# Fifty row gathers per tile into ten accumulator rows, forty of them adding in the DMA

## The chip, the cores and the metric

One core of one Trainium2 chip runs the kernel. The metric is the device time of one execution in microseconds (us). Below, POOL is GpSimd, DVE is VectorE, ACT is ScalarE, PE is TensorE and SP is SyncE. Everything is float32 except the index lists, which are int32.

## What is computed

A recommendation head over B = 16384 items, in rows of D = 128. For every item a history of L = 50 indices is looked up in a table of 91718 rows (index 0 is padding and counts as nothing), and the mean of the rows found is one of six node features. A small graph attention, a squeeze gate, bilinear products of node pairs and a three-layer perceptron follow. Cut to what matters here:

```python
id_feat  = item_emb[item_id]
seq_emb  = item_emb[item_seq]                       # (B, 50, 128)
mask     = item_seq == 0
seq_emb  = jnp.where(mask[..., None], 0.0, seq_emb)
cnt      = jnp.clip(jnp.sum((~mask).astype(seq_emb.dtype), axis=1, keepdims=True), 1.0)
hist_feat = seq_emb.sum(1) / cnt                    # the sum that the change touches
x = jnp.stack([user_feat, like_feat, view_feat, id_feat, img_feat, hist_feat], axis=1)
# graph attention over the 6 nodes, gate, 15 bilinear pairs, MLP 2688 -> 512 -> 256 -> 1, sigmoid
```

## The kernel before

The 16384 items are 128 tiles of 128 items, one item in each partition. Two slots (`SLOTS = 2`, index `j`) of the input and gather buffers alternate. Every engine runs its own hand-written stream: `over_tiles` lays out the first two tiles, a loop `Fori` over 62 pairs of tiles, and the last two tiles. Engines meet only in semaphores, and there is no scheduler.

**POOL** does the gathers and nothing else. For a tile it waits on `ids_ready`, then issues 51 indirect DMAs from line 328, each of which fetches one table row of 512 bytes for each of the 128 partitions: one for the item's own row (into `mix[:, j, 3, 0, :]`), 42 (`FIRST_ROWS`) into `rows[:, j, 0..41, :]` on semaphore `rows_a_landed[j]`, and 8 into `rows[:, j, 42..49, :]` on `rows_b_landed[j]`. Nothing in the tile's list of 51 waits for anything but `ids_ready` at its head.

**DVE** sums the rows. `sum_first_rows` (line 502) waits for the first 42 and reduces them into `rows[:, j, 50, :]`. It is issued at the end of the preceding tile's work. At the head of the tile, line 518 waits for the last 8 and reduces those and the partial sum (9 rows) into `hist_sum`, line 521 scales it by `inv_count` into `mix[:, j, 5, 0, :]` (`hist_ready`), and PE's transpose on line 685 waits for that. The rest of the tile follows: scores, attention (the long products and sums of lines 552 and 559), gate, pairs (line 601), and `early` of the next tile (its image branch). In the middle, after line 559, `make_ids` (lines 425 to 437) prepares the indices for the tile after the next one in the same slot, replaces padding by the index of an added zero row, and raises `ids_ready`. That order also protects `rows` and `ids_use` of a slot from being overwritten too soon.

**PE** transposes and multiplies (`layer1` on line 660 is its largest part), **ACT** copies and evaluates functions, and **SP** loads indices, image rows and categories two tiles ahead.

Of the kernel before, what the change touches and what calls it, by code (L numbers as in the profile page):

```python
# [12 lines left out]
P = 128  # L13
NODES = 6
HEADS = 4
FIRST_ROWS = 42
LATE_FROM = 2
SLOTS = 2
LN_EPS = BN_EPS = 1e-5
# [2 lines left out]
def build_rec_head(nc, ids, item_mm, cates, item_emb, cate_emb, mm_w, mm_b, ln_g, ln_b, gnn_W, gnn_a,  # L22
# [3 lines left out]
    ALU, ACT, AX = mybir.AluOpType, mybir.ActivationFunctionType, mybir.AxisListType  # L26

    B, L = ids.shape[0], ids.shape[1] - 1
    ZERO_ROW = item_emb.shape[0] - 1
    D = item_emb.shape[1]  # L30
# [13 lines left out]
    with ctx:  # L44
        def sb(name, shape, dt=fp32):
            return ctx.enter_context(nc.sbuf_tensor(name, shape, dt))
# [4 lines left out]
        def sem(name):  # L51
            return ctx.enter_context(nc.semaphore(name))
# [29 lines left out]
        ids_use = sb("ids_use", [P, SLOTS, L + 1], int32)  # L82
# [2 lines left out]
        inv_count = sb("inv_count", [P, SLOTS, 1])  # L85
        mm_sb = sb("mm_sb", [P, SLOTS, D])
        cates_sb = sb("cates_sb", [CATES, SLOTS, 2, P], int32)
        rows = sb("rows", [P, SLOTS, L + 1, D])


        onehot = sb("onehot", [CATES, 2, P])
# [8 lines left out]
        hist_sum = sb("hist_sum", [P, D])  # L100
# [48 lines left out]
        mm_loaded = [sem(f"mm_loaded{j}") for j in range(SLOTS)]  # L149
        cates_loaded = [sem(f"cates_loaded{j}") for j in range(SLOTS)]  # L150
        id_row_landed = [sem(f"id_row_landed{j}") for j in range(SLOTS)]
        rows_a_landed = [sem(f"rows_a_landed{j}") for j in range(SLOTS)]
        rows_b_landed = [sem(f"rows_b_landed{j}") for j in range(SLOTS)]
        gathers_begun = sem("gathers_begun")
        loads_begun = sem("loads_begun")
        small_loaded = sem("small_loaded")
# [25 lines left out]
        cate_rows_copied = sem("cate_rows_copied")  # L182
        idimgT_ready = sem("idimgT_ready")
        idimgT_copied = sem("idimgT_copied")
        rows_a_summed = sem("rows_a_summed")
        rows_summed = sem("rows_summed")
        hist_ready = sem("hist_ready")
        histT_ready = sem("histT_ready")
# [44 lines left out]
        def value(eng, x):  # L233

            return x if isinstance(x, int) else eng.snap(x)

        def over_tiles(eng, tile):

            for j in range(SLOTS):
                tile(0, j, j == 0, False)  # L240
            with eng.Fori(1, LAST) as i:  # L241
                for j in range(SLOTS):
                    tile(i, j, False, False)
            for j in range(SLOTS):
                tile(LAST, j, False, True)
# [5 lines left out]
        def following(i, j):  # L251

            return (i, j + 1) if j + 1 < SLOTS else (i + 1, 0)
# [29 lines left out]
        @block.sync  # L283
        def _(sp):
            def load_ids(row, j):
                sp.dma_start(ids_raw[:, j, :], ids[bass.ds(row, P), :]).then_inc(ids_loaded[j], 16)

            def load_mm(row, j):
                sp.dma_start(mm_sb[:, j, :], item_mm[bass.ds(row, P), :]).then_inc(mm_loaded[j], 16)

            def load_cates(row, j):
                sp.dma_start(cates_sb[:, j, :, :],
                             cates[:, bass.ds(row, P)].partition_broadcast(CATES)).then_inc(cates_loaded[j], 16)

            for j in range(SLOTS):
                load_ids(j * P, j)
            for j in range(SLOTS):
                load_mm(j * P, j)
                load_cates(j * P, j)


            with sp.Fori(0, LAST) as i:
                for j in range(SLOTS):
                    n = value(sp, SLOTS * i + j + 1)
                    row = value(sp, (SLOTS * (i + 1) + j) * P)
                    sp.wait_ge(ids_ready, n)
                    sp.sem_inc(loads_begun, 1)
                    load_ids(row, j)
                    sp.wait_ge(mmT_ready, n)
                    sp.sem_inc(loads_begun, 1)  # L310
                    load_mm(row, j)
                    sp.wait_ge(onehot_ready, n)
                    sp.sem_inc(loads_begun, 1)
                    load_cates(row, j)
            sp.wait_ge(outT_ready, 1)
            sp.dma_start(out.rearrange("(t p) -> t p", p=P), outT[:]).then_inc(out_stored, 16)
            sp.wait_ge(out_stored, 16)

        @block.gpsimd
        def _(pool):  # L320
            nc.gpsimd.memset(ident[:], 0.0).then_inc(zeros_made, 1)
            pool.wait_ge(zeros_made, 1)
            nc.gpsimd.affine_select(out=ident[:], in_=ident[:], compare_op=ALU.not_equal, fill=1.0, base=0,
                                    pattern=[[-1, P]], channel_multiplier=1).then_inc(ident_made, 1)
            nc.gpsimd.iota(cate_no_i[:], pattern=[[0, 1]], base=0, channel_multiplier=1).then_inc(cate_no_made, 1)

            def gather(dst, j, column):
                return nc.gpsimd.indirect_dma_start(  # L328
                    out=dst, out_offset=None, in_=item_emb,
                    in_offset=bass.IndirectOffsetOnAxis(ap=ids_use[:, j, column:column + 1], axis=0))  # L330

            def tile(i, j, first, last):

                pool.wait_ge(ids_ready, value(pool, SLOTS * i + j + 1))  # L334
                pool.sem_inc(gathers_begun, 1)  # L335
                gather(mix[:, j, 3, 0, :], j, 0).then_inc(id_row_landed[j], 16)
                for k in range(FIRST_ROWS):
                    gather(rows[:, j, k, :], j, 1 + k).then_inc(rows_a_landed[j], 16)
                for k in range(FIRST_ROWS, L):
                    gather(rows[:, j, k, :], j, 1 + k).then_inc(rows_b_landed[j], 16)  # L340

            over_tiles(pool, tile)

# [76 lines left out]
        def _(dve):  # L420
# [57 lines left out]
            def early(i, j):  # L478

                n = value(dve, SLOTS * i + j + 1)  # L480
                loaded = value(dve, 16 * (i + 1))

                dve.wait_ge(y_ready, n)
                nc.vector.bn_stats(ln_stats[:], ps_y).then_inc(stats_ready, 1)
                dve.wait_ge(cates_loaded[j], loaded)
                dve.wait_ge(stats_ready, n)
                nc.vector.tensor_scalar(onehot[:], cates_sb[:, j, :, :], cate_no[:, 0:1], None, ALU.is_equal
                                        ).then_inc(onehot_ready, 1)
                nc.vector.bn_aggr(ln_mv[:], ln_stats[:]).then_inc(meanvar_ready, 1)
                dve.wait_ge(meanvar_ready, n)  # L490
                nc.vector.scalar_tensor_tensor(ps_y, ps_y, ln_mv[:, 0:1], lng_bc[:], ALU.subtract, ALU.mult
                                               ).then_inc(centred, 1)
                dve.wait_ge(std_ready, n)
                nc.vector.reciprocal(ln_rstd[:], ln_std[:]).then_inc(rstd_ready, 1)  # L494
                dve.wait_ge(centred, n)
                dve.wait_ge(rstd_ready, n)
                nc.vector.scalar_tensor_tensor(img_pre[:], ps_y, ln_rstd[:, 0:1], lnb_bc[:], ALU.mult, ALU.add
                                               ).then_inc(img_pre_ready, 1)

            def sum_first_rows(i, j):  # L500
                dve.wait_ge(rows_a_landed[j], value(dve, 16 * FIRST_ROWS * (i + 1)))
                nc.vector.tensor_reduce(rows[:, j, L, :], rows[:, j, 0:FIRST_ROWS, :].rearrange("p l d -> p d l"),  # L502
                                        AX.X, ALU.add).then_inc(rows_a_summed, 1)

            def score_last_layer(i, j):
                n = value(dve, SLOTS * i + j + 1)
                dve.wait_ge(h2_ready, n)
                nc.vector.tensor_tensor(h2w[:], ps_h2, w3_bc[:], ALU.mult).then_inc(h2_weighted, 1)
                dve.wait_ge(h2_weighted, n)
                t = value(dve, SLOTS * i + j)  # L510
                nc.vector.tensor_reduce(logits[:, bass.ds(t, 1)], h2w[:], AX.X, ALU.add).then_inc(logits_ready, 1)

            def tile(i, j, first, last):
                n = value(dve, SLOTS * i + j + 1)

                dve.wait_ge(rows_b_landed[j], value(dve, 16 * (L - FIRST_ROWS) * (i + 1)))
                dve.wait_ge(rows_a_summed, n)
                nc.vector.tensor_reduce(hist_sum[:], rows[:, j, FIRST_ROWS:L + 1, :].rearrange("p l d -> p d l"),  # L518
                                        AX.X, ALU.add).then_inc(rows_summed, 1)
                dve.wait_ge(rows_summed, n)  # L520
                nc.vector.tensor_scalar(mix[:, j, 5, 0, :], hist_sum[:], inv_count[:, j, 0:1], None, ALU.mult  # L521
# [83 lines left out]

                if not last or j + 1 < SLOTS:
                    early(*following(i, j))
                    sum_first_rows(*following(i, j))

            early(0, 0)  # L610
            sum_first_rows(0, 0)
            over_tiles(dve, tile)
            score_last_layer(LAST, SLOTS - 1)

# [167 lines left out]
```

## Time and profile before

| | |
|---|---|
| median of 2 runs | 8229.01 us (8227.64 to 8230.39) |
| span of the profiled execution | 8226.9 us |
| POOL busy | 6175.9 us, 75% of the span |
| DVE busy | 4705.8 us, 57% |
| PE busy (matmul) | 4678.6 us, 57% |
| ACT busy | 1713.5 us, 21% |
| DMA engines, queue of the gathers | 19.9% of 16 engines |

The page shows busy shares over the whole span, the costliest groups of instructions with the idle time just before them and what ended it, and the chain of work that ended last. Two things need care. A gather's row on POOL is the making of its DMA descriptors, and the data moves afterwards. And "issue" is time before an instruction in which the engine waited for nothing that the profile shows, so on POOL the busy share alone does not tell whether the engine has any room.

### The profile page before, as it was taken

Reading aid. Unit: us, or ns where it says so; the run is one execution under the profiler, and the core shown is the slowest. Engines: PE = TensorE matmul, PEld = TensorE weight load, DVE = VectorE, ACT = ScalarE, POOL = GpSimd, SP = SyncE. Lnnn points to the kernel's source line nnn. Section 1 sums busy time; section 2 is a strip of 40 time slices with the busy share of each in tenths; the row PEclk is TensorE's granted clock in tenths of the full one; section 3 lists DMA queues with packets and bytes.
Section 4 is the critical chain, followed back from the end, with each engine's and each line's share of the span. In section 5 each row is a group of like instructions: output and inputs, shape, how many; then the busy total and the mean of one; then the engine's idle time right before and its main releaser. Section 6 shows DMA issues by size and latency. Waiting matters only on the chain.

```text
span 8226.9 us, 48649 instructions
## 1 busy us (share of the span) xinstructions
PE 4678.6 (57%) x14593; PEld 2536.4 (31%) x14593; DVE 4705.8 (57%) x5398; ACT 1713.5 (21%) x2819; POOL 6175.9 (75%) x6535
## 2 busy tenths in 40 slices
PE   3556555555555555655555555555565555555565
PEld 2333333332333233332333233323333233323333
DVE  4555556555555555555655555555655565555555
ACT  1221212121222222121222122222222122212222
POOL 7777777777777777777777777777777777777775
PEclk8777777777777777777777777777777777777777
DMA  3222222222222222222222222222222222222221
GB/s 91 54 54 54 54 54 54 54 55 54 54 54 55 54 54 54 54 54 54 54 54 54 54 54 54 54 54 54 54 54 54 54 54 54 54 54 54 54 54 38
DMA packets 257025, 449.79 MB, mean 55 GB/s; under 512 B 127851, under 2 KB 149494, under 8 KB 257014
## 3 DMA queue, kind: packets, MB, share of 16 engines
q0 software_dynamic: 208896, 428.24, 19.9%
q1 hardware_dynamic: 41232, 13.26, 0.7%
q10 hardware_dynamic: 6886, 8.16, 0.3%
q8 instruction: 5, 0.08, 0.0%
q14 instruction: 6, 0.05, 0.0%
HBM read 449.15 MB, written 0.07 MB: 55 GB/s over the span
## 4 chain that ended last, share of the span: by engine, by line
POOL 74%; issue 25%; PE 0%; DVE 0%; POOLq 0%; ACT 0%; DMA 0%
POOL rows L328 73%; POOL mix L328 1%; PE ps_h L660 0%; DVE ps_gs L559 0%; POOLq L241 0%; DVE mix L552 0%; DMA rows<-in_item_emb,ids_use 0%; POOLq L335 0%; DVE hist_sum L518 0%; PE ps_gs L679 0%; POOLq L334 0%; DMA ids_raw<-in_ids 0%; PE ps_gs L697 0%; ACT L354 0%; POOLq L44 0%
## 5 line engine op out<-in xcount | busy, mean ns | idle before, releaser
L328 POOL DMA_INDIRECT rows<-in_item_emb,ids_use x6400 | 6054.1, 946 | 1950.3 <-issue 1950.3
L660 PE MATMUL ps_h<-w_sb,pairT 128*128 128x512 f32 x3840 | 2030.6, 672 | 7.3
L502 DVE TENSOR_REDUCE rows<-rows 128x128 f32<-128x5376 f32 x128 | 1168.1, 9126 | 1194.9 <-DMA rows<-in_item_emb,ids_use 1194.9
L685 PE MATMUL ps_x<-ident,mix 128*128 128x128 f32 x128 | 60.8, 475 | 2191.2 <-DVE mix L521 2191.2
L660 PE MATMUL ps_h<-w_sb,gT 128*128 128x512 f32 x1536 | 1018.6, 801 | 113.7 <-ACT gT L403 113.7
L660 PEld LDWEIGHTS ps_h<-w_sb,pairT 128*128 128x128 f32 x3840 | 781.1, 218 | 957.2 <-issue 844.0
L559 DVE TENSOR_REDUCE ps_gs<-mix 128x768 f32<-128x4608 f32 x128 | 1027.8, 8030 | 4.4
L685 PEld LDWEIGHTS ps_x<-ident,mix 128*128 128x128 f32 x128 | 23.3, 182 | 2203.0 <-DVE mix L521 2203.0
L697 PE MATMUL ps_gs<-ident,g 128*128 128x128 f32 x768 | 193.3, 423 | 720.5 <-DVE g L570 720.5
L390 ACT COPY xT<-ps_x 128x128 f32<-128x128 f32 x128 | 33.9, 265 | 2420.3 <-PE ps_x L685 2420.3
L552 DVE TENSOR_TENSOR mix<-att,ps_hp 128x3840 f32<-128x3840 f32 x128 | 531.6, 4153 | 4.4
L660 PEld LDWEIGHTS ps_h<-w_sb,gT 128*128 128x128 f32 x1536 | 356.7, 256 | 487.7 <-issue 322.8
L621 PE MATMUL ps_hp<-gnn_sb,xT 128*128 128x128 f32 x1280 | 402.5, 411 | 116.3 <-ACT xT L373 70.8
L601 DVE TENSOR_TENSOR pairT<-ps_hp,sT 128x640 f32<-128x640 f32 (+4 forms) x640 | 309.2, 550 | 240.1 <-PE ps_hp L711 240.1
L593 DVE COPY sT<-ps_gs 128x768 f32<-128x768 f32 x128 | 122.6, 958 | 553.8 <-PE ps_gs L704 553.8
L697 PEld LDWEIGHTS ps_gs<-ident,g 128*128 128x128 f32 x768 | 142.2, 215 | 827.1 <-DVE g L570 827.1
L361 ACT COPY mmT<-ps_x 128x128 f32<-128x128 f32 x128 | 33.9, 265 | 1472.7 <-PE ps_x L630 1472.7
L518 DVE TENSOR_REDUCE hist_sum<-rows 128x128 f32<-128x1152 f32 x128 | 266.8, 2085 | 116.9 <-DMA rows<-in_item_emb,ids_use 116.9
L354 ACT ACT_TABLE_LOAD x256 | 328.4, 1283 | 4.5
L621 PEld LDWEIGHTS ps_hp<-gnn_sb,xT 128*128 128x128 f32 x1280 | 268.3, 260 | 180.7 <-issue 97.7
L679 PE MATMUL ps_gs<-w_sb,h1T 128*128 128x256 f32 x1024 | 255.2, 392 | 86.4 <-ACT h1T L383 86.4
L494 DVE RECIPROCAL ln_rstd<-ln_std 128x1 f32<-128x1 f32 x128 | 21.0, 164 | 489.4 <-ACT ln_std L369 489.4
(108 smaller groups left out, 5143.4 us busy)
## 6 DMA issues: line engine op xcount, KB each, us to landing
rows<-in_item_emb,ids_use POOLq DMA_INDIRECT x6400, 2.5
mm_sb<-in_item_mm SPq DMA_DIRECT2D x128, 64.0 KB
w_sb<-in_mlp_w ACTq DMA_DIRECT2D x1, 5376.0 KB, 26.3
ids_raw<-in_ids SPq DMA_DIRECT2D x128, 25.5 KB
cates_sb<-in_cates SPq DMA_DIRECT2D x128, 11.0 KB
mix<-in_item_emb,ids_use POOLq DMA_INDIRECT x128, 2.5
w_sb<-in_mlp_w ACTq DMA_DIRECT2D x1, 512.0 KB
bi_sb<-in_bi_W ACTq DMA_DIRECT2D x1, 320.0 KB
```

Source lines behind the costliest of these rows:

```text
L328: return nc.gpsimd.indirect_dma_start(out=dst, out_offset=None, in_=item_emb, in_offset=bass.IndirectOffsetOnAxis(ap=ids_use[:, j, column: ...
L354: nc.scalar.activation(unused[:], ln_eps[:], function)
L502: nc.vector.tensor_reduce(rows[:, j, L, :], rows[:, j, 0:FIRST_ROWS, :].rearrange("p l d -> p d l"), AX.X, ALU.add).then_inc(rows_a_summed, 1)
L518: nc.vector.tensor_reduce(hist_sum[:], rows[:, j, FIRST_ROWS:L + 1, :].rearrange("p l d -> p d l"), AX.X, ALU.add).then_inc(rows_summed, 1)
L552: nc.vector.tensor_tensor(mix[:, j, :, 1:NODES, :].rearrange("p n m (h o) -> p n (m h) o", h=HEADS), att[:, :, 1:NODES, :].rearrange("p n ...
L559: nc.vector.tensor_reduce(v, mix[:, j, :, :, :].rearrange("p n m d -> p n d m"), AX.X, ALU.add).then_inc(v_ready, 1)
L593: nc.vector.tensor_copy(sT[:].rearrange("p n s -> p (n s)"), ps_gs[:, NODES * P:2 * NODES * P]).then_inc(sT_copied, 1)
L601: nc.vector.tensor_tensor(pairT[:, PAIR0[a]:PAIR0[a] + others, :], ps_hp[:, a * P:(a + 1) * P].unsqueeze(1).to_broadcast([P, others, P]), ...
L621: nc.tensor.matmul(ps_hp[:, m * D:(m + 1) * D], xT[:, m, :], gnn_sb[:].rearrange("p h o -> p (h o)"), start=True, stop=True)
L660: return nc.tensor.matmul(ps_h1[:], lhsT, w1_sb[:, k, :], start=False, stop=stop)
L679: step = nc.tensor.matmul(ps_h2, h1T[:, k, :], w2_sb[:, k, :], start=False, stop=k == H1 // P - 1)
L697: step = nc.tensor.transpose(ps_gs[:, k * P:(k + 1) * P], g[:, k, :], ident[:])
```

## The change

The buffer `rows` shrinks from 51 to 10 rows per slot (`SUMS = 10`), in two groups of five (`GROUP = 5`) with a semaphore each. The first turn of ten gathers of a tile writes the ten rows; turns two to five (forty gathers) add to them in the DMA (`compute_op` is an add). An adding gather must not start before the earlier gather into its row has landed, so POOL waits, ahead of each group of five from the second turn on, until that group's earlier gathers have landed: 8 waits per tile, each with a `sem_inc`. On DVE `sum_first_rows` is gone, and the reduce at the head of a tile takes the ten rows at once after waiting for both groups.

```diff
-FIRST_ROWS = 42
+SUMS = 10
+GROUP = 5
...
-        rows = sb("rows", [P, SLOTS, L + 1, D])
+        rows = sb("rows", [P, SLOTS, SUMS, D])
...
-            def gather(dst, j, column):
+            def gather(dst, j, column, op=ALU.bypass):
                 return nc.gpsimd.indirect_dma_start(
                     out=dst, out_offset=None, in_=item_emb,
-                    in_offset=bass.IndirectOffsetOnAxis(ap=ids_use[:, j, column:column + 1], axis=0))
+                    in_offset=bass.IndirectOffsetOnAxis(ap=ids_use[:, j, column:column + 1], axis=0), compute_op=op)
...
-                for k in range(FIRST_ROWS):
-                    gather(rows[:, j, k, :], j, 1 + k).then_inc(rows_a_landed[j], 16)
-                for k in range(FIRST_ROWS, L):
-                    gather(rows[:, j, k, :], j, 1 + k).then_inc(rows_b_landed[j], 16)
+                for turn in range(L // SUMS):
+                    for u in range(SUMS // GROUP):
+                        if turn:
+                            pool.wait_ge(group_landed[j][u], value(pool, 16 * L // 2 * i + 16 * GROUP * turn))
+                            pool.sem_inc(gathers_begun, 1)
+                        for a in range(u * GROUP, (u + 1) * GROUP):
+                            gather(rows[:, j, a, :], j, 1 + turn * SUMS + a, ALU.add if turn else ALU.bypass
+                                   ).then_inc(group_landed[j][u], 16)
...
-            def sum_first_rows(i, j):
-                dve.wait_ge(rows_a_landed[j], value(dve, 16 * FIRST_ROWS * (i + 1)))
-                nc.vector.tensor_reduce(rows[:, j, L, :], rows[:, j, 0:FIRST_ROWS, :].rearrange("p l d -> p d l"),
-                                        AX.X, ALU.add).then_inc(rows_a_summed, 1)
...
-                dve.wait_ge(rows_b_landed[j], value(dve, 16 * (L - FIRST_ROWS) * (i + 1)))
-                dve.wait_ge(rows_a_summed, n)
-                nc.vector.tensor_reduce(hist_sum[:], rows[:, j, FIRST_ROWS:L + 1, :].rearrange("p l d -> p d l"),
+                for u in range(SUMS // GROUP):
+                    dve.wait_ge(group_landed[j][u], value(dve, 16 * L // 2 * (i + 1)))
+                nc.vector.tensor_reduce(hist_sum[:], rows[:, j, :, :].rearrange("p l d -> p d l"),
                                         AX.X, ALU.add).then_inc(rows_summed, 1)
```

On POOL, in the first tile of the loop, `mix` being the item's own row, before:

```order
L328 DMA mix<-in_item_emb,ids_use 128x128 [waits ids_ready]
L328 DMA rows<-in_item_emb,ids_use 128x128 x50
L334 REGISTER_ALU
L328 DMA mix<-in_item_emb,ids_use 128x128 [waits ids_ready]
L328 DMA rows<-in_item_emb,ids_use 128x128 x50
L241 REGISTER_ALU
L241 COMPARE_AND_BRANCH
```

and the head of the same place after the change (the pattern goes on for two more turns):

```order
L327 DMA mix<-in_item_emb,ids_use 128x128 [waits ids_ready]
L327 DMA rows<-in_item_emb,ids_use 128x128 x10
L339 ISA
L327 DMA rows<-in_item_emb,ids_use 128x128 [waits group_landed0_0]
L327 DMA rows<-in_item_emb,ids_use 128x128 x4
L327 DMA rows<-in_item_emb,ids_use 128x128 [waits group_landed0_1]
L327 DMA rows<-in_item_emb,ids_use 128x128 x4
L339 REGISTER_ALU
L327 DMA rows<-in_item_emb,ids_use 128x128 [waits group_landed0_0]
L327 DMA rows<-in_item_emb,ids_use 128x128 x4
L327 DMA rows<-in_item_emb,ids_use 128x128 [waits group_landed0_1]
L327 DMA rows<-in_item_emb,ids_use 128x128 x4
```

The count of gathers is still 51 and their order is the same. One list of 50 without a wait is now ten free gathers and eight groups of five, each with a wait on its first gather.

On DVE, around the head of a tile (second tile of the loop), before:

```order
L497 SCALAR_TENSOR_TENSOR img_pre<-ps_x,ln_rstd,lnb_bc 128x128 [waits rstd_ready,centred]
L501 REGISTER_ALU
L502 TENSOR_REDUCE rows<-rows 128x128 [waits rows_a_landed1]
L518 TENSOR_REDUCE hist_sum<-rows 128x128 [waits rows_a_summed,rows_b_landed1]
L521 TENSOR_SCALAR mix<-hist_sum,inv_count 128x128 [waits rows_summed]
L526 COPY scores<-ps_hp 128x40 [waits hp_ready]
```

and after the change:

```order
L500 SCALAR_TENSOR_TENSOR img_pre<-ps_x,ln_rstd,lnb_bc 128x128 [waits rstd_ready,centred]
L516 TENSOR_REDUCE hist_sum<-rows 128x128 [waits group_landed1_1,group_landed1_0]
L519 TENSOR_SCALAR mix<-hist_sum,inv_count 128x128 [waits rows_summed]
L524 COPY scores<-ps_hp 128x40 [waits hp_ready]
L527 TENSOR_TENSOR e<-scores 128x144 [waits scores_copied]
```

The reduce of line 502 is gone, and the one that remains waits for the last gathers in both groups.

## Rows read from the trace of the kernel before

**Rows 1.** The page: busy us of each engine, share of the span, instructions.
```profile
span 8226.9 us, 48649 instructions
PE 4678.6 (57%) x14593; PEld 2536.4 (31%) x14593; DVE 4705.8 (57%) x5398; ACT 1713.5 (21%) x2819; POOL 6175.9 (75%) x6535
POOL 74%; issue 25%; PE 0%; DVE 0%; POOLq 0%; ACT 0%; DMA 0%
```

**Rows 2.** Waits of POOL: engine line waited for, us in total, times, longest us.
```profile
POOL rows L328 <- issue: 1950.3, 6400, 0.3
POOL mix L328 <- issue: 38.7, 127, 0.3
POOL mix L328 <- DVE inv_count L437: 2.7, 1, 2.7
```

**Rows 3.** Line 328 alone: durations, and DMA to landing.
```profile
L328 POOL DMA_INDIRECT rows<-in_item_emb,ids_use x6400: 940/944/11323, 5.7 to 8167.4; - x194
L328 POOL DMA_INDIRECT mix<-in_item_emb,ids_use x128: 940/944/1107, 4.3 to 8104.8; - x128
DMA to landing us min/median/max: 2.4/2.5/6.1
```

**Rows 4.** Timeline of POOL over one tile's end and the next one's start.
```profile
4027.16 0.94 POOL L328 DMA_INDIRECT rows<-in_item_emb,ids_use  x1 [0.31 <-issue]
4028.41 0.94 POOL L328 DMA_INDIRECT mix<-in_item_emb,ids_use  x1 [0.30 <-issue]
4029.66 0.95 POOL L328 DMA_INDIRECT rows<-in_item_emb,ids_use  x1 [0.30 <-issue]
...
4084.58 0.94 POOL L328 DMA_INDIRECT rows<-in_item_emb,ids_use  x1 [0.30 <-issue]
...
4090.82 0.95 POOL L328 DMA_INDIRECT rows<-in_item_emb,ids_use  x1 [0.30 <-issue]
4092.07 0.95 POOL L328 DMA_INDIRECT mix<-in_item_emb,ids_use  x1 [0.30 <-issue]
```

**Rows 5.** Timeline of DVE around the same heads of tiles.
```profile
4029.83 2.08 DVE L518 TENSOR_REDUCE hist_sum<-rows 128x128 f32<-128x1152 f32 x1 [1.03 <-DMA rows<-in_item_emb,ids_use]
...
4051.05 0.17 DVE L437 RECIPROCAL inv_count<-count 128x1 f32<-128x1 f32 x1
...
4083.37 9.12 DVE L502 TENSOR_REDUCE rows<-rows 128x128 f32<-128x5376 f32 x1 [9.26 <-DMA rows<-in_item_emb,ids_use]
```

**Rows 6.** The page, costliest groups: the two reduces and what PE waits for.
```profile
L502 DVE TENSOR_REDUCE rows<-rows 128x128 f32<-128x5376 f32 x128 | 1168.1, 9126 | 1194.9 <-DMA rows<-in_item_emb,ids_use 1194.9
L518 DVE TENSOR_REDUCE hist_sum<-rows 128x128 f32<-128x1152 f32 x128 | 266.8, 2085 | 116.9 <-DMA rows<-in_item_emb,ids_use 116.9
L685 PE MATMUL ps_x<-ident,mix 128*128 128x128 f32 x128 | 60.8, 475 | 2191.2 <-DVE mix L521 2191.2
```

**Rows 7.** POOL's other work, by line: xcount, busy us, mean ns, idle before.
```profile
L323 POOL TENSOR_SCALAR_AFFINE_SELECT ident<-ident 128x128 f32<-128x128 f32 x1 | 0.3, 283 | 0.2 <-POOL ident L321 0.2
L325 POOL IOTA cate_no_i<- 11x1 int32 x1 | 0.1, 118 | 0.0
L775 POOL MEMSET const-float32-1.0<- 128x1 f32 x1 | 0.1, 105 | 0.0
```

**Rows 8.** The page, DMA queue of the gathers: packets, MB, share of 16 engines.
```profile
q0 software_dynamic: 208896, 428.24, 19.9%
```

**Rows 9.** Timeline of the start and the end of the span, several engines.
```profile
4.25 1.11 POOL L328 DMA_INDIRECT mix<-in_item_emb,ids_use  x1 [2.68 <-DVE inv_count L437]
...
39.25 11.36 DVE L475 TENSOR_TENSOR w_sb<-w_sb,bn1g_bc 128x10752 f32<-128x10752 f32 x1 [12.76 <-DMA w_sb<-in_mlp_w]
...
8167.44 0.95 POOL L328 DMA_INDIRECT rows<-in_item_emb,ids_use  x1 [0.30 <-issue]
...
8224.97 0.36 SPq L316 DMA_DIRECT2D out_probs<-outT  x1
```

More of the change, by code:

```diff
@@ L151, in build_rec_head @@
         id_row_landed = [sem(f"id_row_landed{j}") for j in range(SLOTS)]
-        rows_a_landed = [sem(f"rows_a_landed{j}") for j in range(SLOTS)]
-        rows_b_landed = [sem(f"rows_b_landed{j}") for j in range(SLOTS)]
+        group_landed = [[sem(f"group_landed{j}_{u}") for u in range(SUMS // GROUP)] for j in range(SLOTS)]
         gathers_begun = sem("gathers_begun")
@@ L184, in build_rec_head @@
         idimgT_copied = sem("idimgT_copied")
-        rows_a_summed = sem("rows_a_summed")
         rows_summed = sem("rows_summed")
@@ L607, in tile @@
                     early(*following(i, j))
-                    sum_first_rows(*following(i, j))
             early(0, 0)
-            sum_first_rows(0, 0)
             over_tiles(dve, tile)
```

## The prediction

> **What bounds the kernel now.** I read the busy shares of the page first, then POOL's waits, then its timeline. The shares mislead: POOL is busy for 75% of the span, and DVE and PE for 57% each [rows 1]. But the chain that ended last is 74% POOL and 25% "issue" [rows 1], and POOL's waits show what that issue time is: about 0.3 us before each gather, never longer, 1950.3 us over 6400 gathers, and just one wait in the whole program for another engine, 2.7 us at the start [rows 2]. In the timeline a gather follows a gather every 1.25 us: 0.94 of descriptor making and 0.30 of gap [rows 4]. The first starts at 4.25 us and the last of the 6528 at 8167.44 us [rows 9], so the pitch is 8163.2 / 6527 = 1.2507 us, and a tile costs 51 x 1.2507 = 63.8 us. After the last gather 59.5 us are left (8226.9 - 8167.4), the last tile's own work. So the span is 4.25 us of start, 6527 pitches of POOL and a tail of 59.5 us. No other engine sets it: DVE waits 1194.9 us ahead of its first reduce and 116.9 ahead of the second, both for gathers, and PE waits 2191.2 us for the scaled sum [rows 6].
>
> Two facts matter later. The gather at the head of a tile carries a wait, an increment and register work, and its gap is the same 0.30 us as the others [rows 4]. And its wait was met long ago: the indices for the tile that starts at 4092.07 were ready at 4051.2 (the reciprocal at 4051.05) [rows 4, 5], 41 us ahead. DVE makes those indices in its work behind each sum, which the change moves only by the small terms below.
>
> **What the change removes.** The reduce of 42 rows, 128 times 9.126 us or 1168.1 us of DVE [rows 6]. It lies beside POOL's gathers, and what ended the idle time ahead of it was itself a gather's landing. The reduce ends (4083.37 + 9.12 = 4092.49) before the last gathers of the tile have landed [rows 5, 4]. Removing it takes nothing from the path. Could it slow the gathers that run beside it? Those at 4084.58 and 4090.82 took 0.94 and 0.95 us, the same as the median 0.944 [rows 3, 4]. So nothing comes back there either.
>
> The Trainium skill (SBUF — State Buffer, Who interferes with whom) says that on trn2 a `tensor_reduce` of DVE never contends with GpSimd for the port pair they share, while a `tensor_tensor` with both inputs in SBUF does. The trace agrees on both: the longest gather, 11323 ns [rows 3], is about as long as line 475's product of two SBUF operands, 11.36 us [rows 9], the only DVE instruction of that length. By that rule, too, the removed reduces give POOL nothing.
>
> **What it adds on DVE.** The remaining reduce takes 128x1280 instead of 128x1152 elements. The slope between the two reduces is (9126 - 2085) / (5376 - 1152) = 1.667 ns per element [rows 6], so 128 more cost 0.21 us and the instruction takes 2.30 us. It delays every tile's work behind the last gather by 0.21 us, which POOL doesn't see (41 us of slack), except in the last tile: +0.2 us on the tail.
>
> **What it adds on POOL: the waits.** Per tile 8 waits with 8 increments, 1024 in all. A group's last gather starts 6 pitches before the same group's next turn: the other group's five lie between. That is 6 x 1.25 = 7.5 us, and a gather lands 2.4 to 2.5 us after its issue, 6.1 us at worst [rows 3]. The nearest row to check on is the last gather of a tile, which starts at 4027.16 and releases the reduce at 4029.83, 2.67 us later [rows 4, 5]. The wait is met with 4.8 us to spare, and the head of a tile shows that a met wait costs no gap. Behind a waiting gather stand all later gathers of POOL, and for those DVE, PE and ACT wait in turn, so if that cover goes, each microsecond counts fully. I take 0; the upper bound is one more gap of 0.30 us for each wait, 307 us.
>
> **What it adds on POOL: the adding gathers.** 40 of 50, so 5120 in all. This is the term that decides, and the trace has no such instruction. Any extra time x in making one costs 5120x. Below: nothing extra, if POOL only marks its descriptors as adding. A gain I exclude, since the same 128 table rows go to the same 128 places and an add needs no less. Above: adding needs the old value, so each of the 128 elements has two sources and one destination instead of one and one. A plain gather has 0.946 us; some 0.11 us of it I take as the fixed start of any POOL instruction (the memset and iota of a few bytes take 105 and 118 ns [rows 7]), which leaves 0.84 us for 128 source and 128 destination descriptors. If source and destination sides are made side by side and the source side is the longer, twice the sources double it: x = 0.84. If they share the time evenly, half as many again: x = 0.42. If most of the 0.84 is fixed, only the bare making of 128 more counts; the nearest row is the affine select, which computes and writes 128 positions per partition in 283 - 118 = 165 ns [rows 7]: x = 0.17. I take the middle of the last two, x = 0.30 us: the affine select is the only row that prices a computed position, at little over a nanosecond, and an even split is the only one that needs no further assumption.
>
> The Trainium skill (Collectives: The Full Stack, The bandwidth ceiling) says that an add in the DMA engines needs two source reads and emits two read descriptors where a copy emits one. By it the source side has 256 descriptors for 128, which is the 0.17 to 0.84 us side of the bounds. No row here shows an adding DMA.
>
> **The sum**, against the profiled execution:
> - span before: 8226.9 us
> - waits: 0; removed reduce: 0; longer last reduce: +0.2 us
> - adding gathers: 5120 x 0.30 = +1536 us
> - span after: about 9763 us. The median of the runs is 2.1 us above the span, so 9765 us.
>
> A tile then has 11 x 1.25 + 40 x 1.55 = 75.8 us of POOL, DVE falls to about 4706 - 1168 + 27 = 3565 us busy, and both DVE and PE wait longer for the sum. Nothing else comes up to the path: with the gathers slower, the ids are ready earlier relative to their use and the waits between groups have 6 x 1.55 = 9.3 us.
>
> **Rivals.**
> 1. *An adding gather costs POOL the same.* Then the pitch stays 1.25 us, the removed reduce was covered, and the time is 8226.9 + 0.2 + 2.1 = 8229 us: no change. For it: the descriptor count that POOL must write may be nearly free beside a fixed part, and the trace can't tell, since every gather has the same 128 rows. It decides for "no change" as long as x stays under 2% of 8229, 165 us / 5120 = 0.032 us per gather. Against it: 0.032 us is 3.4% of the 0.946, a small allowance for a second source of every element. The Trainium skill (DMA: Bandwidth & Descriptors, Anatomy of one DMA) calls descriptor generation small, with many descriptors emitted before the cost shows. Under that rule this rival is the case; the trace's 0.946 us of POOL for each gather, against 2.5 us to landing [rows 3], doesn't contradict it.
> 2. *The source side doubles POOL's work.* x = 0.84: 8227 + 4301 + 2 = 12530 us. For it: two sources, and a gather's source side has the indices to read. Against it: all of the time would have to hang on the number of sources.
> 3. *The landing becomes the bound.* The add reads, adds and writes on the DMA engines. If a group lands only L us after its last gather starts and L is over 7.5 us, a turn takes 5.0 + L instead of 12.5 us; there are 4 such turns in 128 tiles. At L = 10 us that is 2.5 x 512 = 1280 us, 9509 us in all. It decides (2%) from 7.8 us. Against it: 2.5 us would have to triple. The DMA engines are 19.9% taken by the gathers' queue [rows 8], 0.25 us each per gather; even doubled they are far under the pitch. With it goes the case that every wait costs a gap of its own, 8536 us.
> 4. *Faster.* What POOL loses beside DVE's work is the mean 946 against the median 944 ns, 13 us in all, so even with all of that back it is 0.2%. Over 2% would take gathers that are cheaper with the add.
>
> **How the numbers follow.** About 2% is what a measurement of this kernel can tell from no change. Chances: the forecast's case (x from 0.03 to 0.45 us, 8390 to 10530 us) 48%; x above that, rival 2, 14%; rival 3 with the cost of waits 8%; rival 1, no change, 28%; faster 2%. The predicted time is that of the likeliest, 9765 us, whose own range is 9100 (x = 0.17) to 10380 us (x = 0.42). The whole range must hold rival 1, so it begins at 8215 us, and it ends at 10900 us (x = 0.52), which leaves out most of rival 2 and little else, some 13%. Faster 0.02, within 2% 0.28, slower 0.48 + 0.14 + 0.08 = 0.70.
>
> **What would show each step.** In the changed kernel the gather line should have two sorts of duration, 11 in 51 at 0.94 us and 40 in 51 near 1.25 us; if all are at 0.94 us, rival 1 holds. POOL's waits should still name only issue; a wait for the rows' DMA of more than a few microseconds in all means rival 3, and a gap of 0.6 us before every fifth gather means that waits cost. The gathers' DMA share should rise over 19.9% of 16 engines if each add reads twice. DVE's reduce should take 2.30 us and its idle time end with the landing. The prediction is wrong if x is outside 0.03 to 0.45 us, or if a wait, not the making, sets the pitch.

## The result

| | before | after |
|---|---|---|
| median | 8229.01 us (2 runs) | 11343.42 us (2 runs, 11342.31 to 11344.53) |
| span of the profiled execution | 8226.9 us | 11342.3 us |
| ratio | | 1.3785, 95% interval 1.3759 to 1.3811 |

The change makes the kernel 3114 us slower. The forecast was slower, but 9765 us, and the stated range ended at 10900.

The page of the kernel after, the lines that answer to [rows 1, 8] (busy time by engine, the queue of the gathers, the chain that ended last) and to [rows 6]:

```profile
span 11342.3 us, 49731 instructions
PE 4670.8 (41%) x14593; PEld 2527.7 (22%) x14593; DVE 3558.0 (31%) x5270; ACT 1714.3 (15%) x2819; POOL 9290.3 (82%) x6535
...
q0 software_dynamic: 782336, 428.24, 27.9%
...
POOL 75%; issue 22%; DMA 2%; PE 0%; DVE 0%; POOLq 0%; ACT 0%; DVEq 0%
...
L681 PE MATMUL ps_x<-ident,mix 128*128 128x128 f32 x128 | 60.8, 475 | 5319.0 <-DVE mix L519 5319.0
L516 DVE TENSOR_REDUCE hist_sum<-rows 128x128 f32<-128x1280 f32 x128 | 294.3, 2299 | 5569.3 <-DMA rows<-in_item_emb,ids_use 5569.3
```

POOL's busy time rose by 3114.4 us (6175.9 to 9290.3), the whole loss. DVE's fell by 1148 us and bought nothing: ahead of the one reduce of rows that is left, DVE now waits 5569.3 us for the gathers. PE and ACT do what they did. The kernel is bound by the same engine as before, and that engine has more to do.

POOL's waits, and line 327 alone (durations in ns, min/median/max; landing in us), beside [rows 2, 3]:

```profile
POOL rows L327 <- issue: 1888.0, 6196, 0.3
POOL rows L327 <- DMA rows<-in_item_emb,ids_use: 63.3, 204, 1.4
```

```profile
L327 POOL DMA_INDIRECT rows<-in_item_emb,ids_use x6400: 940/1549/12537, 5.9 to 11282.5; - x194
L327 POOL DMA_INDIRECT mix<-in_item_emb,ids_use x128: 993/1000/1143, 4.5 to 11196.3; - x128
...
DMA to landing us min/median/max: 2.4/3.3/14.3
```

The idle time ahead of gathers that waited for landed rows comes to 63.3 us over 204 times, 0.31 us each, which is the gap that every gather has. Only one is longer, 1.4 us, in the first tile. POOL's timeline across the head of a tile shows where the time is:

```profile
4064.83 1.55 POOL L327 DMA_INDIRECT rows<-in_item_emb,ids_use  x1 [0.30 <-issue]
4066.68 1.01 POOL L327 DMA_INDIRECT mix<-in_item_emb,ids_use  x1 [0.30 <-issue]
4068.00 0.97 POOL L327 DMA_INDIRECT rows<-in_item_emb,ids_use  x1 [0.30 <-issue]
4069.27 0.94 POOL L327 DMA_INDIRECT rows<-in_item_emb,ids_use  x1 [0.30 <-issue]
...
4079.27 0.95 POOL L327 DMA_INDIRECT rows<-in_item_emb,ids_use  x1 [0.30 <-issue]
4080.52 1.57 POOL L327 DMA_INDIRECT rows<-in_item_emb,ids_use  x1 [0.31 <-issue]
4082.39 1.55 POOL L327 DMA_INDIRECT rows<-in_item_emb,ids_use  x1 [0.30 <-issue]
...
4091.64 1.54 POOL L327 DMA_INDIRECT rows<-in_item_emb,ids_use  x1 [0.30 <-DMA rows<-in_item_emb,ids_use]
```

There are two sorts of gather: plain ones at 0.94 us and adding ones at 1.55. All have the same 0.30 us gap, a met wait included (4091.64). The step comes with the first adding gather of a tile, not after some have piled up. The extra is 1.549 - 0.944 = 0.605 us; 5120 x 0.605 = 3098 us. The first two plain gathers behind adding ones are slower by 0.06 and 0.03 us, the first adding one by 0.02: 0.11 us per tile, about 14 us in all. Together that is some 3112 of the 3114 us.

### The profile page after: what moved, and what is told of

The parts are those of the page before. It is cut to its first block, busy times and chain, and to the rows that moved or that the text cites. A ratio compares the mean times of both kernels' runs of the same rounds, so it can differ in the third digit from the quotient of the medians.

```text
span 11342.3 us, 49731 instructions
## 1 busy us (share of the span) xinstructions
PE 4670.8 (41%) x14593; PEld 2527.7 (22%) x14593; DVE 3558.0 (31%) x5270; ACT 1714.3 (15%) x2819; POOL 9290.3 (82%) x6535
## 3 DMA queue, kind: packets, MB, share of 16 engines
q0 software_dynamic: 782336, 428.24, 27.9%
## 4 chain that ended last, share of the span: by engine, by line
POOL 75%; issue 22%; DMA 2%; PE 0%; DVE 0%; POOLq 0%; ACT 0%; DVEq 0%
POOL rows L327 74%; DMA rows<-in_item_emb,ids_use 2%; POOL mix L327 1%; PE ps_h L656 0%; DVE ps_gs L557 0%; POOLq L240 0%; DVE mix L550 0%; POOLq L339 0%; DVE hist_sum L516 0%; POOLq L334 0%; POOLq L340 0%; PE ps_gs L675 0%; DMA ids_raw<-in_ids 0%; POOLq L45 0%; PE ps_gs L693 0%
## 5 line engine op out<-in xcount | busy, mean ns | idle before, releaser
L327 POOL DMA_INDIRECT rows<-in_item_emb,ids_use x6400 | 9161.4, 1431 | 1951.3 <-issue 1888.0
L516 DVE TENSOR_REDUCE hist_sum<-rows 128x128 f32<-128x1280 f32 x128 | 294.3, 2299 | 5569.3 <-DMA rows<-in_item_emb,ids_use 5569.3
L619 PEld LDWEIGHTS ps_hp<-score_w,xT 128*128 128x128 f32 x1280 | 277.8, 268 | 0.0
L619 PE MATMUL ps_hp<-score_w,xT 128*128 128x8 f32 x1280 | 235.8, 257 | 0.0
```

The costliest lines, as they stand in the source:

```text
L327: return nc.gpsimd.indirect_dma_start(out=dst, out_offset=None, in_=item_emb, in_offset=bass.IndirectOffsetOnAxis(ap=ids_use[:, j, column: ...
L516: nc.vector.tensor_reduce(hist_sum[:], rows[:, j, :, :].rearrange("p l d -> p d l"), AX.X, ALU.add).then_inc(rows_summed, 1)
L619: return nc.tensor.matmul(ps_sc[:, m * SC:(m + 1) * SC], xT[:, m, :], score_w[:].rearrange("p t h -> p (t h)"), start=True, stop=True)
```

## The experiments

Two questions were open: does the 0.605 us belong to the adding gather itself or to the turns and waits that came with it, and what does it depend on? A run of the kernel before stood beside each group of experiments (medians 8229.39 and 8229.21 us). Where a kernel was run once, that is said.

### All gathers plain, turns and waits kept

```diff
-                            gather(rows[:, j, a, :], j, 1 + turn * SUMS + a, ALU.add if turn else ALU.bypass
+                            gather(rows[:, j, a, :], j, 1 + turn * SUMS + a, ALU.bypass
                                    ).then_inc(group_landed[j][u], 16)
```

> The changed kernel with its turns, groups and waits kept, but all 50 gathers of a tile plain copies (each turn overwrites the last, so the history sum holds ten rows only). If making an adding gather costs POOL the extra 0.605 us, all of the loss goes: gathers all at 0.944 us, about 8229 us. If the waits and turns cost by themselves, it stays above 8229 us: 8 waits per tile at one gap of 0.30 us would be 8536 us.

Measured: 8237.41 us (10 runs), ratio to the kernel before 1.001, interval 1.000 to 1.0019. Line 327 in its profile:

```profile
L327 POOL DMA_INDIRECT rows<-in_item_emb,ids_use x6400: 940/944/12117, 5.7 to 8176.6; - x194
```

Nearly the whole loss goes with the add. Ten rows per slot, the eight waits per tile, the missing 42-row reduce and the longer last one change the time by 8 us together. So removing DVE's 1168 us of reduces gained nothing, and the met waits cost nothing that shows: the gap ahead of a gather stays 0.30 us. About 2 us of the 8 are at the start, where the weights are loading, the first group's rows land late (25.98), and the one long gather takes 12117 ns instead of 11323. Most of the rest is in gathers that take longer to make, 88 of 1.0 us or more where the kernel before has 45, 5.8 us together. Nearly all the added ones are the fifth row of a tile, which POOL makes beside a few short DVE instructions, like the third line:

```profile
23.21 0.95 POOL L327 DMA_INDIRECT rows<-in_item_emb,ids_use  x1 [0.30 <-issue]
25.98 1.06 POOL L327 DMA_INDIRECT rows<-in_item_emb,ids_use  x1 [1.82 <-DMA rows<-in_item_emb,ids_use]
...
215.01 1.07 POOL L327 DMA_INDIRECT rows<-in_item_emb,ids_use  x1 [0.30 <-issue]
```

That DVE is what holds them up was not tested.

### Adding, but each into a row of its own and with no waits

```diff
-                for k in range(FIRST_ROWS):
-                    gather(rows[:, j, k, :], j, 1 + k).then_inc(rows_a_landed[j], 16)
-                for k in range(FIRST_ROWS, L):
-                    gather(rows[:, j, k, :], j, 1 + k).then_inc(rows_b_landed[j], 16)
+                for k in range(L):
+                    gather(rows[:, j, k, :], j, 1 + k, ALU.add if k >= 10 else ALU.bypass
+                           ).then_inc(rows_a_landed[j] if k < FIRST_ROWS else rows_b_landed[j], 16)
...
```

Not shown is a memset that zeroes `rows` once, ahead of the first gather. The next three kernels have it too.

> The kernel before with 51 rows per slot and no waits between gathers, but 40 of 50 gathers add, each into a row of its own (on top of what an earlier tile left there, so the output is not the reference's). If the add costs in the making of the gather: 40 of 51 gathers at 1.55 us, 8227 + 5120 x 0.605 = about 11325 us, as the changed kernel. If the turns, the waits or two adds into one row soon after each other cost, it is nearer to 8229 us. If the DMA engines hold POOL back, adds without any wait come denser and are slower than 1.55 us.

Measured: 11347.41 us (one run), close to the 11343.42 of the changed kernel. POOL's memset, then its gathers, with the same median as there:

```profile
1.44 10.97 POOL L326 MEMSET rows<- 128x13056 f32 x1
...
L330 POOL DMA_INDIRECT rows<-in_item_emb,ids_use x6400: 940/1549/11203, 15.5 to 11285.6; - x194
```

The memset makes the first of these gathers start 9.6 us later than in the changed kernel (15.5 against 5.9). Without it the run would be at about 11338 us, an estimate, and 6 us under the changed kernel.

The two runs together settle the first question from both sides: waits without adds, 8237 us; adds without waits, 11347 us.

### Fewer partitions

```diff
-                for k in range(FIRST_ROWS):
-                    gather(rows[:, j, k, :], j, 1 + k).then_inc(rows_a_landed[j], 16)
...
+                kinds = [(ALU.bypass, 128)] * 10 + [(ALU.bypass, 64)] * 8 + [(ALU.bypass, 32)] * 8 \
+                    + [(ALU.add, 128)] * 8 + [(ALU.add, 64)] * 8 + [(ALU.add, 32)] * 8
+                for k, (op, parts) in enumerate(kinds):
+                    gather(rows[:, j, k, :], j, 1 + k, op, parts
+                           ).then_inc(rows_a_landed[j] if k < FIRST_ROWS else rows_b_landed[j], 16)
...
```

The helper `gather` takes the first `parts` partitions of the destination and of the indices.

> The kernel before, with 50 gathers per tile of six kinds: plain on 128 partitions (10), plain on 64 (8), plain on 32 (8), adding on 128 (8), on 64 (8), on 32 (8). Fewer rows are fetched, so the output is not the reference's; the times of the kinds are read from POOL's timeline. Theory A, a price per element: the add's extra over a plain gather of the same size is 0.605 us on 128, 0.30 on 64, 0.15 on 32. Theory B, a fixed price per adding instruction: 0.605 us extra at each size. The plain gathers show how much of the 0.944 us is fixed: if all per element, 0.47 and 0.24 us on 64 and 32.

Measured: 9640.88 us (one run). One steady row of each kind from POOL's timeline, in the order adding on 128, 64 and 32 partitions, then plain on 128, 64 and 32:

```profile
4022.64 1.54 POOL L330 DMA_INDIRECT rows<-in_item_emb,ids_use  x1 [0.30 <-issue]
...
4035.24 1.42 POOL L330 DMA_INDIRECT rows<-in_item_emb,ids_use  x1 [0.30 <-issue]
...
4050.45 1.34 POOL L330 DMA_INDIRECT rows<-in_item_emb,ids_use  x1 [0.30 <-issue]
...
4064.58 0.94 POOL L330 DMA_INDIRECT rows<-in_item_emb,ids_use  x1 [0.30 <-issue]
...
4076.86 0.90 POOL L330 DMA_INDIRECT rows<-in_item_emb,ids_use  x1 [0.30 <-issue]
...
4086.32 0.86 POOL L330 DMA_INDIRECT rows<-in_item_emb,ids_use  x1 [0.30 <-issue]
```

The extra for adding is 0.60, 0.52 and 0.48 us. Neither theory holds alone: with a quarter of the partitions four fifths of it are left. The plain gather behaves alike: 0.86 of its 0.94 us stay at a quarter of the size. So most of a gather's time on POOL does not depend on its number of rows.

### Fewer bytes

```diff
+                kinds = [(ALU.bypass, 128)] * 10 + [(ALU.bypass, 64)] * 8 + [(ALU.bypass, 32)] * 8 \
+                    + [(ALU.add, 128)] * 8 + [(ALU.add, 64)] * 8 + [(ALU.add, 32)] * 8
+                for k, (op, cols) in enumerate(kinds):
+                    gather(rows[:, j, k, :], j, 1 + k, op, cols
...
```

Here the second number is the columns fetched, 4 bytes each.

> The kernel before, with 50 gathers per tile on 128 partitions: plain of 512 bytes per partition (10), of 256 (8) and of 128 (8), adding of 512 (8), 256 (8) and 128 (8). It fetches parts of rows, so the output is not the reference's. Theories A and B (descriptor making on POOL): the bytes make no difference, adding gathers 1.55 us at each width and plain ones 0.94. Theory C (the DMA engines' adding holds POOL back): 1.55 us falls towards 0.94 with the bytes, to about 1.25 at 256 and 1.1 at 128.

Measured: 10110.4 us (one run). The steady row of an adding gather of 512 bytes, one of 128, and a plain one of 128:

```profile
4061.52 1.54 POOL L330 DMA_INDIRECT rows<-in_item_emb,ids_use  x1 [0.30 <-issue]
...
4085.61 1.55 POOL L330 DMA_INDIRECT rows<-in_item_emb,ids_use  x1 [0.30 <-issue]
...
4051.59 0.94 POOL L330 DMA_INDIRECT rows<-in_item_emb,ids_use  x1 [0.30 <-issue]
```

A quarter of the bytes changes neither. Theory C had wanted about 1.1 us at 128 bytes, so the bytes that the DMA engines add do not hold POOL back. The number of packets is the same at each width and is not tested by this run; the next one bears on it.

### Down to four partitions, and adding without indices

```diff
+                kinds = [(ALU.bypass, 16)] * 6 + [(ALU.bypass, 8)] * 6 + [(ALU.bypass, 4)] * 6 \
+                    + [(ALU.add, 16)] * 6 + [(ALU.add, 8)] * 6 + [(ALU.add, 4)] * 6
...
+                for k in range(len(kinds), L):
+                    nc.gpsimd.dma_start(rows[:, j, k, :], item_emb[P * k:P * (k + 1), :],
+                                        accum_op=ALU.add if k >= 43 else ALU.bypass
...
```

> The kernel before with other gathers: per tile plain on 16, 8 and 4 partitions (6 each), adding on 16, 8 and 4 (6 each), then 14 direct DMAs without indices, of 128 rows that lie in order, 7 plain and 7 adding. Most rows are not fetched and the direct ones are others, so the output is not the reference's. The runs on 128, 64 and 32 partitions left an extra of about 0.44 us per adding gather that did not shrink with the partitions. Theory E, a fixed step in POOL's program per adding DMA: the extra is about 0.44 us on 16, 8 and 4 alike, and a direct DMA that adds has it too. Theory F, a price per DMA engine that takes part (16 engines at 16 partitions or more, 8 and 4 below): 0.44 us on 16, 0.22 on 8, 0.11 on 4 partitions. If the extra belongs to the index lookup, the adding direct DMA costs what the plain one costs.

Measured: 7986.83 us (one run). Adding on 16, 8 and 4 partitions, then plain on 16, 8 and 4:

```profile
4003.72 1.30 POOL L330 DMA_INDIRECT rows<-in_item_emb,ids_use  x1 [0.30 <-issue]
...
4015.06 1.32 POOL L330 DMA_INDIRECT rows<-in_item_emb,ids_use  x1 [0.30 <-issue]
...
4023.22 1.33 POOL L330 DMA_INDIRECT rows<-in_item_emb,ids_use  x1 [0.30 <-issue]
...
4041.51 0.84 POOL L330 DMA_INDIRECT rows<-in_item_emb,ids_use  x1 [0.30 <-issue]
...
4050.74 0.85 POOL L330 DMA_INDIRECT rows<-in_item_emb,ids_use  x1 [0.30 <-issue]
...
4056.58 0.86 POOL L330 DMA_INDIRECT rows<-in_item_emb,ids_use  x1 [0.30 <-issue]
```

The extra is 0.46 to 0.47 us and flat from 16 partitions down to 4, where theory F wanted it to fall to a half and a quarter. So the 0.605 us of the real gather is about 0.46 us per adding instruction and some 0.15 us that grow with the partitions.

The queue's packets (packets, MB, share of 16 engines) bear on both parts. Each line is a stretch of three gathers: adding on 64 partitions in the run above with fewer partitions (4035.50 to 4040.68 us), then plain on 4 (4054.3 to 4057.8) and adding on 4 (4020.8 to 4025.7) in this one:

```profile
q0 software_dynamic: 240, 0.10, 16.3%
...
q0 software_dynamic: 96, 0.01, 1.6%
q0 software_dynamic: 96, 0.01, 2.0%
```

On 4 partitions a gather has 32 packets whether it adds or not, and the extra is still 0.47 us: the fixed part doesn't come from more packets. An adding gather has 80 packets on 64 partitions and 144 on 128, where a plain one keeps 32, so the growing part may be the price of the additional ones. That is a match of numbers, and no run tests it.

The direct DMAs overlap one another on POOL, so their pitch is read from their ends. In narrow windows the timeline gives rows whose end (start plus length) is that of the last of them; first two that end with plain ones, then two that end with adding ones:

```profile
4027.47 1.55 POOL L344 DMA_DIRECT2D rows<-in_item_emb  x2
4027.99 1.56 POOL L344 DMA_DIRECT2D rows<-in_item_emb  x2
...
4030.13 3.55 POOL L344 DMA_DIRECT2D rows<-in_item_emb  x3
4030.68 3.88 POOL L344 DMA_DIRECT2D rows<-in_item_emb  x3
```

Plain ones end at 4029.02 and 4029.55, 0.53 us apart, adding ones at 4033.68 and 4034.56, 0.88 apart. Adding costs 0.35 us here too, so that much isn't part of the index lookup. But these DMAs are of 128 rows, and beside the 0.60 us of an indirect gather of 128 they leave 0.25 us which may belong to the indices or to the way in which these overlap. What POOL does in that time the traces don't show, and it stays open.

### Twenty-five accumulator rows

```diff
-SUMS = 10
+SUMS = 25
 GROUP = 5
```

The wait counts are changed to match: `16 * GROUP * (L // SUMS)` for each tile.

> The changed kernel with 25 accumulator rows in five groups of five: 25 of 50 gathers add instead of 40. At 0.605 us for each: 8229 + 3200 x 0.605 = 10165 us, and some 4 us of longer last reduce. A price of the turns or of adding at all, in place of one per adding gather, would give something nearer to 8229 or to 11343 us.

Measured: 10181.97 us (one run), against the 10165 + 4 expected. The loss is in proportion to the number of adding gathers: (10181.97 - 8229.21) / 3200 = 0.610 us each, and (11343.42 - 8229.01) / 5120 = 0.608 in the changed kernel.

### One group of ten

```diff
 SUMS = 10
-GROUP = 5
+GROUP = 10
```

The wait counts are changed to match here too.

> The changed kernel with one group of ten: each turn waits for the landing of the whole turn before it, with nothing in between. The landing of the last gather, 2.5 us from a plain one's issue and 3.3 from an adding one's, less the 1.25 and 1.85 us after which the next would have started, is uncovered: 1.25 + 3 x 1.45 = 5.6 us per tile, 717 us in all, 12060 us. If landing is not what a group waits for, or the queue behind the wait costs nothing, it stays at 11343 us.

Measured: 12460.65 us (one run), 1117 us over the changed kernel where 717 were expected. POOL's timeline over the first two waits of a tile, then the chain of work across the second one:

```profile
4000.66 0.94 POOL L327 DMA_INDIRECT rows<-in_item_emb,ids_use  x1 [0.30 <-issue]
4004.04 1.56 POOL L327 DMA_INDIRECT rows<-in_item_emb,ids_use  x1 [2.43 <-DMA rows<-in_item_emb,ids_use]
...
4020.71 1.55 POOL L327 DMA_INDIRECT rows<-in_item_emb,ids_use  x1 [0.31 <-issue]
4024.66 1.55 POOL L327 DMA_INDIRECT rows<-in_item_emb,ids_use  x1 [2.40 <-DMA rows<-in_item_emb,ids_use]
...
4020.71 3.17 DMA rows<-in_item_emb,ids_use
...
4023.92 0.74 issue
4024.66 1.55 POOL rows L327
```

A wait that isn't met costs more than the landing. The adding gather of 4020.71 has landed at 4023.88, and the next one starts at 4024.66, 0.78 us later. Of the 3.38 us between the last plain gather (4000.66) and the first adding one (4004.04), some 0.8 are left in the same way. What was expected of this run had nothing for that. The idle time beyond the normal 0.30 us is 2.1 us and a little more, four times per tile: 8.7 x 128 = 1110 us. This is the price that the two groups of five avoid.

### A version that beats both

The longest gather of the kernel before, 11323 ns in [rows 3], started at 40.10 us and so lay beside line 475's product [rows 9]. Here DVE first copies the factor to PSUM, and the product reads it from there.

```diff
+            nc.vector.tensor_copy(ps_gs[:, 0:H1], bn1g_bc[:]).then_inc(prep_step, 1)
+            dve.wait_ge(prep_step, 5)
             dve.wait_ge(w1_loaded, 16)
-            nc.vector.tensor_tensor(w1_sb[:], w1_sb[:], bn1g_bc[:].unsqueeze(1).to_broadcast([P, KC, H1]),
+            nc.vector.tensor_tensor(w1_sb[:], w1_sb[:], ps_gs[:, 0:H1].unsqueeze(1).to_broadcast([P, KC, H1]),
```

> The kernel before, with the one-off scaling of the 10752 columns of w1_sb on line 475 reading its factor from PSUM instead of from a second operand in SBUF. If that instruction held back the one gather of 11.3 us, the gather takes about 0.95 us and the whole runs 10.4 us less, about 8219 us. If the length of both was a coincidence, 8229 us.

Measured: 8218.39 us (11 runs) against 8229.21, ratio 0.9987, interval 0.9978 to 0.9996. DVE's product is as long as before, and POOL's gathers run on beside it:

```profile
41.89 11.35 DVE L477 TENSOR_TENSOR w_sb<-w_sb,ps_gs 128x10752 f32<-128x10752 f32 x1 [12.38 <-DMA w_sb<-in_mlp_w]
...
L328 POOL DMA_INDIRECT rows<-in_item_emb,ids_use x6400: 940/944/1351, 5.7 to 8157.7; - x194
```

The gain is 10.8 us, 0.13% of the time but clear of the noise, and the 11.3 us gather is gone (maximum 1351 ns). The Trainium skill (SBUF — State Buffer, Who interferes with whom) says that a `tensor_tensor` with both inputs in SBUF contends with GpSimd's reads. This run agrees: one operand was moved, at the price of a small copy, and the gather beside the product was no longer held up. It was the only gather of the kernel before that was held up for long.

## Why the prediction was wrong

- **The bound.** Right. POOL was saturated at 75% "busy", and every microsecond added to it is in the result: 3114.4 us more busy time, 3115.4 us more span.
- **The removed reduce is worth nothing.** Right. With all gathers plain and that reduce gone, the time is 8237 us.
- **The longer last reduce.** 2.30 us forecast, 2299 ns measured; DVE's busy time 3565 forecast, 3558.0 measured.
- **The waits cost nothing.** Right as to a met wait: 0.30 us ahead of a waiting gather as of any other. The sum had landing at 2.5 us; it takes 3.3 us for an adding gather, and an unmet wait costs 0.78 us on top. Six pitches of 1.85 us still hide that.
- **The adding gathers: this is the step that failed.** The step took x = 0.30 us, "the middle of the last two"; the trace has 0.605. The mechanism (POOL needs longer to make an adding gather) and the count (5120) were right, and the term was sized at half. The working split the 0.946 us into a small fixed start of 0.11 and 0.84 us for descriptors, and let x come from the descriptors alone. The runs show that the fixed part is the large one: on 4 partitions a plain gather still takes 0.86 us, so less than 0.1 us grows with the elements, and of the extra 0.605 about 0.46 is a price per adding instruction that none of the three bounds had in it. The affine select's 0.17 us, used for the making of 128 more, came close to the 0.15 that grow with the partitions; nothing shows that the two are the same kind of work, so this counts as luck.
- **The range.** It was cut at x = 0.52 us, short of the upper bound of 0.84 us that the same paragraph had worked out. The measured x lies between them. The prediction gave an x above 0.45 us a chance of 14%. Where the term that decides has no row, its upper bound belongs in the range.
- **The rival of no change** decided at 0.032 us per gather and falls with the first adding row of the timeline. The rule put beside it, from the Trainium skill (DMA: Bandwidth & Descriptors, Anatomy of one DMA), that descriptor generation is small and many descriptors come before a cost shows, agrees with the small part that the number of rows has in a plain gather (0.08 us between 32 and 128). It doesn't agree with the whole: making a gather takes POOL 0.94 us and an adding one 1.55, and that sets the time of this kernel. The measurement decides.
- **The rival of doubled work** (12530 us) overstates; its 0.84 us rested on the same wrong split.
- **The rival of late landing** falls: landing takes 3.3 us (median) where the rival needed more than 7.5, and POOL's waits for landed rows come to 63.3 us, all but one of them the usual gap. The DMA engines do have more to do: 27.9% of 11342.3 us is 3164 us of each, against 19.9% of 8226.9, 1637 us, for the same bytes counted. That is 1637 / 6528 = 0.25 us for a plain gather and (3164 - 1408 x 0.25) / 5120 = 0.55 us for an adding one, a factor of 2.2. The Trainium skill (Collectives: The Full Stack, The bandwidth ceiling) says that an add needs two source reads. The rise agrees with that in its direction. An adding gather of 128 rows also has 144 packets in place of 32, but that isn't all of it: on 4 partitions, with 32 packets each, the adding ones take 2.0% of 4.9 us and the plain ones 1.6% of 3.5, a factor of 1.75. With POOL as the bound it costs nothing.

## What to carry to other kernels

Where POOL issues DMAs back to back, count its instructions and their kind, not bytes or rows: here a gather costs 0.86 us even for four rows, and an adding one 0.46 us more for four rows and 0.60 for 128, so moving a sum from an idle engine into the DMA puts a price on the engine that has no room. First ask whether the engine to be relieved is waited for at all: DVE stood idle for 1195 us ahead of the very instruction that was removed. And when one operation has no row in the trace, a fixed part must be among its bounds beside a part per element.

## What was unexpected of the hardware

- An adding gather of 128 rows makes 144 packets and a plain one 32: (782336 - 1408 x 32) / 5120 = 144, where the kernel before has 208896 / 6528 = 32. The bytes counted are the same 428.24 MB.
- Of a plain gather's 0.94 us on POOL, 0.84 to 0.86 us stay at 16, 8 and 4 partitions, and to the order of 0.01 us the time even rises from 16 to 4.
- A plain DMA of 128 rows without indices has a pitch of 0.53 us on POOL, against 1.25 us for an indirect one. The direct ones overlap one another, with no gap.
- Behind adding gathers the next plain ones are slower for a moment: 1.01 and 0.97 us, then 0.94.
- After a wait that isn't met, POOL's next gather starts 0.78 us after the rows have landed (4023.88 to 4024.66 in the run with one group of ten).
